# Attention scores in row-tiled float32r, with a planned order of steps, projections in token parts and zero products at both ends

### Which function is being tuned?

```python
x = L0_attn_x                                             # (4, 1024, 256)
x = x + layernorm(attention0(layernorm(x)))               # 16 heads of 16, causal
x = x + layernorm(experts(layernorm(x), topk_idx, topk_weight, ...))   # 16 experts, inner size 176
x = x + layernorm(attention1(layernorm(x)))               # 16 heads of 16, causal, position bias
x = x + layernorm(layernorm(x) @ binary(L1_ffn_weight).T + L1_ffn_bias)
# attention: softmax(q k^T * scale + mask [+ slope * (k - q)]) v, then a 256x256 output product
```

### Which lines change?

The six stacked bf16 blocks are gone. ScalarE rounds a projection to float32r and VectorE takes the remainder; TensorE then places both parts by products with a 0/1 matrix (`select`), 64 rows to a head, so that two heads stand in the upper and lower half of the rows, and the two engines copy the result to qT and kT. No row goes through DMA except the maxima and, in the second layer, the positions. Scores are made for pairs of heads by matmuls on 64 rows each, into two PSUM banks; the causal mask is added by TensorE for both uses, and VectorE and ScalarE read both banks in one instruction. The plan of the steps gives three slots of two banks to whichever step comes next. The second projection runs in parts of 4, 2 and 2 token tiles, the first part with its placing beside the experts. The experts have up to 11 chunks of weights under way. At the very start TensorE multiplies 27 blocks of zeros, and 30 before the linear stage. Further, the preparation of shares and biases and a half of the first normalisation stand earlier.

```diff
-Q_BLOCKS = [0, 1, 2, 0, 1, 0]
...
-QK_ROWS = 6 * HD
...
+def parts_of(layer):
+    return [Part(1, 0, CT), Part(0, MT_TILES, CT), Part(0, 0, MT_TILES)] if layer else [Part(u, 0, CT) for u in range(2)]
...
-IN_FLIGHT = 4
+IN_FLIGHT = 11
+FIRST_IN_FLIGHT = 4
...
+def pairs_together(columns):
+    return PAIRS if 2 * columns <= C else 1
...
+        offers = []
+        if turns:
+            start = c.transpose_start(turns[0][1])
+            offers.append((start, -2.0 if c.low[turns[0][1]] + BACK <= c.pe + 0.05 else 0.5, turns))
+        if maxima:
+            start, (cost, _) = c.slot_free(), c.maximum(maxima[0])
+            offers.append((start, c.dve - (start + cost + DRAIN) - EARLY_MAXIMA[layer], maxima))
+        if scores and scores[0][1] in c.rows and c.buffer_free(scores[0]) < NEVER:
+            start, (cost, _) = c.score_start(scores[0]), c.score(scores[0])
+            waits = max(c.act, c.buffer_free(scores[0])) - (start + cost + DRAIN)
+            offers.append((start, (waits - EARLY_SCORES[layer]) * SCORES_WEIGHT[layer], scores))
+        if values and c.values_start(values[0][1:]) < NEVER:
+            offers.append((c.values_start(values[0][1:]), VALUES_AT[layer] if len(values) <= VALUES_MOST else -1.5, values))
...
+        _, _, taken = min(offers, key=lambda offer: START_WEIGHT * (offer[0] - c.pe) + offer[1])
+        s = taken.pop(0)
+        c.step(s)
...
+def keep_busy(nc, t, bank, count):
+    zeros = t["idle_zeros"]
+    for _ in range(count):
+        nc.tensor.matmul(t["psum"][:, bank, :], zeros[:, 0:P], zeros[:, P:P + C], start=True, stop=True, skip_group_check=True)
...
+    def lower(dve, i):
+        m = order[i][1]
+        here = slice(0, width(i))
+        if i == 0:
+            dve.wait_ge(t["early_loaded"], 16 * len(early))
+        dve.wait_ge(rounded, i + 1)
+        nc.vector.scalar_tensor_tensor(parts[:, i % 3, 1, here].bitcast(F32R), psum[:, product_bank(i), here],
+                                       t["b_qk"][:, layer, m:m + 1], parts[:, i % 3, 0, here], ALU.add, ALU.subtract)\
+            .then_inc(low_done, 1)
...
+    def leave_second(dve, i):
+        m = order[i][1]
+        source = psum[:, select_bank(i, 1):select_bank(i, 1) + 2, 0:width(i)]
+        dve.wait_ge(selected, 2 * i + 2)
+        if m >= 2:
+            dve.wait_ge(t["select_made"], 1)
+            ins = nc.vector.tensor_scalar(rows_of(i, 1), source, t["ones_column"][:], None, ALU.add)
...
+    def leave_first(act, i):
+        m = order[i][1]
+        source = psum[:, select_bank(i, 0):select_bank(i, 0) + 2, 0:width(i)]
+        act.wait_ge(selected, 2 * i + 1)
+        if m >= 2:
+            act.wait_ge(t["select_made"], 1)
+            ins = nc.scalar.activation(rows_of(i, 0), source, ACT.Identity, bias=t["ones_column"][:])
+        else:
+            ins = nc.scalar.copy(rows_of(i, 0), source)
+        ins.then_inc(first_left, 1)
...
+    def round_high(act, i):
         m = order[i][1]
+        here = slice(0, width(i))
+        if i == 0:
...
+    def select(pe, i, a):
+        m = order[i][1]
+        bank, here = select_bank(i, a), slice(0, width(i))
+        earlier = [(j, b) for j in range(i + 1) for b in range(PAIRS) if (j, b) < (i, a) and select_bank(j, b) == bank]
+        pe.wait_ge(low_done, i + 1)
+        if i == 0:
+            pe.wait_ge(t["select_made"], 1)
+        if earlier:
+            pe.wait_ge(left[earlier[-1][1]], earlier[-1][0] + 1)
+        halves = [slice(ROWS * half, ROWS * half + ROWS) for half in range(2)]
+        for part, kind in enumerate((K_HIGH, K_LOW) if m >= 2 else (Q_HIGH, Q_LOW)):
+            for half in range(2):
+                last = nc.tensor.matmul(psum[:, bank + half, here],
+                                        t["select"][halves[half], a, kind].rearrange("p h b d -> p (h b d)").bitcast(F32R),
+                                        parts[halves[half], i % 3, part, here].bitcast(F32R),
+                                        start=part == 0, stop=part == 1 and layer == 0, skip_group_check=True)
+        if layer == 1:
+            if i == 0 and a == 0:
+                pe.wait_ge(t["pos_loaded"], 16 * 32)
+                pe.wait_ge(t["sizes"], DC + 2)
+            positions = t["pos_k" if m >= 2 else "pos_q"]
+            for half in range(2):
+                at = slice(ROWS * half, ROWS * half + 2 * POS_ROWS)
+                last = nc.tensor.matmul(psum[:, bank + half, here], t["place_positions"][at, 0 if m >= 2 else 1],
+                                        positions[at, m % 2, a, columns(i)],
+                                        start=False, stop=True, skip_group_check=True)
+        last.then_inc(selected, 1)
...
         if layer == 0:
+            pe.wait_ge(t["idle_zeros_set"], 1)
+            keep_busy(nc, t, 7, 27)
             pe.wait_ge(early_loaded, 16 * len(early))
...
+    def add_masks(s, per, width, here, table):
+        columns = here.stop - here.start
+        for part in range(2):
+            for half in range(2):
+                at = slice(ROWS * half, ROWS * half + ROWS)
+                nc.tensor.matmul(psum[:, slot_bank(s) + half, 0:per * width].rearrange("p (a c) -> p a c", a=per)[:, :, here],
+                                 t["eyes"][at, part],
+                                 table[at, part:part + 1, 0:columns].to_broadcast([ROWS, per, columns]),
+                                 start=part == 0, stop=False, skip_group_check=True)
...
+                masked, a0, per, j, k0, keys = maximum_units(layer, qc)[s[2]]
+                wait_for_slot(pe, s)
+                if masked:
+                    add_masks(s, per, keys, slice(keys - masked_keys(layer), keys), t["later_keys"][layer])
+                for a in range(a0, a0 + per):
+                    for half in range(2):
+                        last = nc.tensor.matmul(psum[:, slot_bank(s) + half, (a - a0) * keys:(a - a0 + 1) * keys],
+                                                qT[halves[half], g, qc, a, j * P:(j + 1) * P].bitcast(F32R),
+                                                kT[halves[half], g, a, k0:k0 + keys].bitcast(F32R),
+                                                start=not masked, stop=True, skip_group_check=True)
...
-                    pe.wait_ge(top_arrived[k % 2], 16 * (k // 2 + 1))
-                if e >= DEPTH:
-                    pe.wait_ge(scores_free, e - DEPTH + 1)
-                for h in range(h0, h0 + count):
-                    to = scores[:, e % DEPTH, (h - h0) * (q1 - q0):(h - h0 + 1) * (q1 - q0)]
-                    last = nc.tensor.matmul(to, kT[0:rows_max, g, kb // CT, h, kb % CT * P:(kb % CT + 1) * P], qT[0:rows_max, g, qc, h, q0 - qc * C:q1 - qc * C],
-                                            start=True, stop=not diagonal, skip_group_check=True)
-                    if diagonal:
-                        last = nc.tensor.matmul(to[:, 0:diagonal], t["ident_b"][:], t["unseen"][:, 0:diagonal],
-                                                start=False, stop=True, skip_group_check=True)
+                    pe.wait_ge(top_arrived[k % 2], 32 * (k // 2 + 1))
+                wait_for_slot(pe, s)
+                if diagonal:
+                    add_masks(s, per, q1 - q0, slice(0, diagonal), t["earlier_queries"])
+                for a in range(a0, a0 + per):
+                    for half in range(2):
+                        last = nc.tensor.matmul(psum[:, slot_bank(s) + half, (a - a0) * (q1 - q0):(a - a0 + 1) * (q1 - q0)],
+                                                kT[halves[half], g, a, kb * P:(kb + 1) * P].bitcast(F32R),
+                                                qT[halves[half], g, qc, a, q0 - qc * C:q1 - qc * C].bitcast(F32R),
+                                                start=not diagonal, stop=True, skip_group_check=True)
...
-                nc.scalar.activation(prob[:, v % PROBS, h0:h0 + count, 0:q1 - q0],
-                                     scores[:, e % DEPTH, 0:count * (q1 - q0)].rearrange("p (h q) -> p h q", h=count),
-                                     ACT.Exp).then_inc(scores_free, 1)
+                nc.scalar.activation(prob[:, v % PROBS, a0:a0 + per, :, 0:q1 - q0].rearrange("p a h q -> p h a q"),
+                                     psum[:, slot_bank(s):slot_bank(s) + 2, 0:per * (q1 - q0)]
+                                     .rearrange("p h (a q) -> p h a q", a=per),
+                                     ACT.Exp, scale=SCALE[layer]).then_inc(scores_free, 1)
...
-                diagonal, hs, j, _, keys = maximum_units(layer, qc)[s[2]]
-                if diagonal:
-                    for i, h in enumerate(hs):
-                        cols = bank[:, i * keys:(i + 1) * keys]
-                        last = nc.vector.tensor_tensor_reduce(
-                            cols, cols, t["mask_row"][:, layer, C - keys:C], 1.0, 2 * MASKED, ALU.add, ALU.max,
-                            accum_out=tops[:, k, 0, j, h:h + 1])
-                else:
```

(179 more changed lines are left out.)

636 lines of the change are left out of this document (335 added, 301 removed).

### Where does the old version spend its time?

The page is one execution under the profiler, slowest core; times in us unless marked ns, Lnnn a source line. Parts: engine busy times, 40 slices in busy tenths (PEclk is TensorE's granted clock), DMA queues, the critical chain, the costliest instruction groups (busy, mean ns, idle before and its releaser), DMA issues.

```text
span 459.3 us, 6001 instructions; the slowest of 8 cores (431.2 to 459.3 us)
## 1 busy us (share of the span) xinstructions
PE 370.5 (81%) x2073; PEld 186.0 (40%) x2073; DVE 272.8 (59%) x821; ACT 164.8 (36%) x328; POOL 96.8 (21%) x176
## 2 busy tenths in 40 slices
PE   0699599389799999899899929997775599899652
PEld 0455144134234233234668717675511244434431
DVE  1666978378878888204424712438859569931552
ACT  1244045146164656576210102212112346667111
POOL 1423124476051102312221100001202100000163
PEclk9988558658678888799999969999865779999957
DMA  7035976900000140100062852334543700000001
GB/s 201 25 87 156 165 182 117 224 30 17 4 17 1 40 138 10 51 15 2 18 175 78 153 80 74 100 111 94 136 117 83 145 1 1 2 2 2 0 1 46
DMA packets 29791, 33.29 MB, mean 72 GB/s; under 512 B 9758, under 2 KB 22750, under 8 KB 29743
## 3 DMA queue, kind: packets, MB, share of 16 engines
q1 hardware_dynamic: 21725, 25.27, 22.4%
q0 software_dynamic: 7424, 7.49, 8.2%
q10 hardware_dynamic: 612, 0.15, 0.1%
HBM read 23.62 MB, written 4.78 MB: 62 GB/s over the span
## 4 chain that ended last, share of the span: by engine, by line
PE 61%; DVE 17%; DMA 13%; ACT 3%; POOL 3%; issue 2%; SPq 0%; POOLq 0%; DVEq 0%
PE psum L968 12%; PE psum L954 11%; PE psum L935 10%; PE psum L1393 8%; PE psum L812 6%; DVE psum L1028 6%; DMA w_qkv<-in_w_in 5%; PE psum L1412 4%; DMA qT<-topT 3%; PE psum L1201 3%; DMA kT<-k_parts 2%; PE psum L957 2%; ACT prob L999 2%; DMA x<-in_x 2%; PE psum L826 2%
## 5 line engine op out<-in xcount | busy, mean ns | idle before, releaser
L999 ACT ACTIVATE prob<-psum 128x512 f32<-128x512 f32 (+3 forms) x240 | 120.0, 560 | 122.6 <-PE psum L957 94.4
L935 PE MATMUL psum<-kT,qT 96*128 96x512 bf16 (+5 forms) x288 | 96.7, 406 | 19.9 <-DVE tops L1028 9.7
L1028 DVE CUSTOM_DVE_ANT_0 psum<-psum,mask_row 128x256 f32<-128x256 f32 (+3 forms) x192 | 93.1, 543 | 30.6 <-PE psum L935 29.8
L954 PE MATMUL psum<-qT,kT 99*128 99x512 bf16 (+11 forms) x320 | 92.7, 353 | 10.4 <-DMA qT<-topT 8.3
L968 PE MATMUL psum<-prob,val 128*32 128x512 f32 (+7 forms) x640 | 70.0, 516 | 0.0
L1032 DVE TENSOR_REDUCE tops<-psum 128x1 f32<-128x512 f32 x96 | 62.0, 685 | 11.3 <-PE psum L935 10.2
L935 PEld LDWEIGHTS psum<-kT,qT 96*128 96x128 bf16 (+1 forms) x288 | 26.5, 108 | 84.9 <-DVE tops L1028 39.3
L954 PEld LDWEIGHTS psum<-qT,kT 99*128 99x128 bf16 (+1 forms) x320 | 33.0, 105 | 50.6 <-ACT prob L999 26.1
L957 PE MATMUL psum<-unseen,ident_b 128*128 128x128 bf16 (+1 forms) x256 | 48.7, 223 | 0.0
L415 POOL TENSOR_SCALAR shifted<-moments 128x1 f32<-128x1 f32 (+2 forms) x23 | 5.5, 241 | 167.6 <-DVE moments L402 167.2
L1393 PE MATMUL psum<-normT,w_qkv 128*128 128x256 f32 x128 | 32.7, 400 | 10.0 <-DMA w_qkv<-in_w_in 9.9
(11 more groups left out here) (102 smaller groups left out, 364.4 us busy)
## 6 DMA issues: line engine op xcount, KB each, us to landing
w_qkv<-in_w_in SPq DMA_DIRECT2D x16, 256.0 KB, 2.8
scratch<-in_w_down SPq DMA_DIRECT2D x22, 128.0 KB, 2.8
k_parts<-scratch POOLq DMA_DIRECT2D x9, 192.0 KB, 6.8
kT<-k_parts POOLq DMA_DIRECT2D x9, 192.0 KB, 5.1
w_qkv<-in_w_qkv SPq DMA_DIRECT2D x2, 768.0 KB, 10.4
kT<-scratch SPq DMA_DIRECT2D x24, 64.0 KB, 3.8
w_ffn<-in_w_in SPq DMA_DIRECT2D x6, 256.0 KB, 2.8
q_parts<-scratch SPq DMA_DIRECT2D x6, 192.0 KB, 7.8
```

Of the source, the lines that this page charges most:

```text
L935: last = nc.tensor.matmul(bank[:, i * keys:(i + 1) * keys], qT[0:rows, g, qc, h, j * P:(j + 1) * P], kT[0:rows, g, k0 // C, h, k0 % C:k0 % ...
L954: last = nc.tensor.matmul(to, kT[0:rows_max, g, kb // CT, h, kb % CT * P:(kb % CT + 1) * P], qT[0:rows_max, g, qc, h, q0 - qc * C:q1 - qc ...
L999: nc.scalar.activation(prob[:, v % PROBS, h0:h0 + count, 0:q1 - q0], scores[:, e % DEPTH, 0:count * (q1 - q0)].rearrange("p (h q) -> p h q ...
L1028: last = nc.vector.tensor_tensor_reduce(cols, cols, t["mask_row"][:, layer, C - keys:C], 1.0, 2 * MASKED, ALU.add, ALU.max, accum_out=tops ...
```

### How long did it take before?

| what | us |
|---|---|
| median of 3 runs | 452.17 |
| lowest and highest run | 450.89, 452.24 |
| span of the profiled execution, slowest core | 459.3 |
| spans of the 8 cores | 431.2 to 459.3 |
| its time up to 45: first projection | 45 |
| 45 to 212: first attention | 167 |
| 212 to 310: experts | 98 |
| 310 to 368: second projection, first maxima of the second attention | 58 |
| 368 to 422: rest of the second attention | 54 |
| 422 to 459: output product, linear stage | 37 |

### What did the forecast say?

In the first attention DMA of stacked rows, then TensorE, bound the kernel; VectorE would bind after. Gains of 37, 18 and 24 us, ends give or take 2, make 79 of 459, scaled some 78: 374 us, range 350 to 402.

### Faster or slower?

Change in run time: -9.6%.

| | us |
|---|---|
| before: median, lowest and highest of 6 runs | 451.53, 448.97 to 452.5 |
| after: median, lowest and highest of 6 runs | 409.08, 406.01 to 414.8 |
| ratio, 95% interval | 0.904, 0.8985 to 0.9095 |
| profiled span after, slowest core (core 1); all cores | 409.4; 395.1 to 409.4 |

The kernel is 42 us faster. That is the direction forecast, but the gain is about half of the 78 us in the prediction, and the time lies 7 us above its range. The ratio compares only executions in which no die of the chip ran visibly longer at a lower clock.

A forecast was written before the change was run, and what follows sets the result against it.

The forecast's parts named there:

- First attention: First layer's attention, first maxima ahead and last exponents behind: 125 us, ending near 175 instead of 212, 37 us earlier.
- the score products: First attention, two heads side by side: query-side products (96.7 us) and their twins by key should about halve.
- The mask products: Causal mask products on TensorE: should shrink from 48.7 us.
- VectorE was to bind: First attention after the change: VectorE binds, with maxima at 140 us in all instead of 182, some 95 in the first layer.
- Experts: Expert stretch: load waits of 12.3 us and about 10 us; deeper loading should give back 18 us.
- Second layer: Stretch from 310 to 422 us: without the row transfer, from 112 us to about 88, 24 us gained.
- Ends: Ends of the kernel: give or take 2 us.
- the first projection: Before the first attention: now holds the placing products and their copies, ending near 50 us instead of 45.
- The rival: Score products: 64-row float32r products do not overlap, 0.63 us each against 0.41; about 520 us; slower had chance 0.05.

### Why the forecast had the direction right and the size wrong

**What made it faster.** The main cause is that TensorE makes the scores of two heads side by side on 64 rows each. The score products of the first attention went from 117.8 us (on a core at clock 0.86) to 74.3 (at 0.95), the stretch from 172 to 130 us on the slowest core. With only the products for the exponents put on one set of 64 rows, the stretch took 153 us instead of 130 and the kernel 436 us instead of 397 on cores that kept their clock (median of the slowest core 464.7). In the timelines, at full clock, a pair of products of 512 columns takes 0.50 us side by side and 0.72 us on one set of rows. The Trainium skill, "TensorE: Matmul & The Clock Gate", section "Part 3: Packing small matmuls — row/col tiling", says that products in different row groups run concurrently; the trace agrees, with these 0.50 us for two.

The second cause is that no rows are moved by DMA: the kernel before, with that traffic taken away and zeros in place of the rows, took 436.8 us instead of 452, and in the profiled executions its cores lay within 3 us of each other instead of 28. The zeros could have raised the clock by themselves; that was not told apart. This cause is a matter of the slowest core: on the fastest core before, at clock 0.91 in the first attention, that stretch took 152 us, so 22 of the 41 us were gained there, and the other 20 or so are what the slowest core, with its clock at 0.66 and 0.77, had lost beside it. The third cause is VectorE: with the old price of the masked maxima put into the new kernel it took 432.1 us, 13 us more on cores at kept clock. The prices are not to be added, since TensorE and VectorE share the path: 39 and 15 and 13 us are more than the 42 gained.

**First attention: right in sum, not in its parts.** Of the 79 us forecast between the slowest cores 50 came: the experts fell short by 20 and the second layer by 18, and the start and the end gave 9 more than was said. The forecast made the first attention 42 us shorter and let it end 37 us earlier; it became 41 us shorter on the slowest core and ended 40 earlier. But the score products did not halve, as was said; they fell by 37%, of which a part is the clock (0.86 to 0.95). Side by side against one set of rows, the pair of products came out 1.4 times as fast (0.72 and 0.50 us). The Trainium skill, "TensorEngine Tiling (Array Packing)", section "Theoretical Speedup", gives up to 2x for a dimension of at most 64; the 1.4 lies within that. The mask products grew, from 48.7 to 57.6 us over the kernel, where they were to shrink. VectorE was to bind, and it does not bind alone: on core 2 after the change (397 us), from 80 to 160 us, VectorE is busy 66 us and TensorE 72:

```profile
80.00:160.00 80.00, 72.31 (x745) 32.27 (x744) 66.23 (x81) 52.40 (x60) 15.14 (x29) 1.00 0.17 43
```

The gain not foreseen was the clock: 0.95 in this stretch against 0.65 and 0.81 on the slowest core before. It filled what the products missed, so that the sum agrees is in part luck.

**Experts: the step that failed first.** The forecast counted load waits of 12.3 and about 10 us and gave back 18. The waits did go: one of 1.6 us is left. But the stretch took 92.1 us against 90.3. Two things were wrong. The waits were read from the chain, whose pieces also hold time in which TensorE still worked on earlier products. TensorE itself stood idle for loads only 9.9 us before, 9.0 of them in the one long wait, and 12 us for any reason. Its waits before the change (us in total, times, longest), then the stretch:

```profile
PE psum L1393 <- DMA w_qkv<-in_w_in: 9.9, 2, 9.0
...
218.00:308.00 90.00, 78.14 (x335) 57.54 (x332) 33.68 (x90) 13.41 (x29) 10.40 (x17) 0.94 0.42 99
```

And the change puts the first part of the second layer's projection there, some 19 us of TensorE work (transposes, projection, values, placing products) against some 5 before. TensorE's busy time in the stretch rose from 78 to 88 us, and its idle time fell from 12 to 3: the new work took all that the waits gave back. The forecast priced the waits, too high, and not the work that would fill them.

**Second layer: the step that failed next.** It was to fall by 24 us. From 121 us on the slowest core before, it fell by 6 on the slowest core after (core 1) and by 17 on core 2. Of the difference, 11.5 us are the clock in its projection: the same instructions took 34 us on core 1 and 22.5 on core 2. Why core 1 had the lower clock stays open. Core 1, 280 to 290 us, then core 2 in the same stretch:

```profile
280.00:290.00 10.00, 9.32 (x32) 6.24 (x32) 2.17 (x5) 1.64 (x3) 0.00 (x0) 0.50 0.01 2
...
280.00:290.00 10.00, 9.32 (x68) 6.62 (x66) 4.02 (x8) 4.09 (x9) 0.00 (x0) 1.00 0.04 9
```

The other loss is on both. Before, VectorE took the first maxima between the products of the projection; now they begin behind it, so the attention starts empty. The chain of waits on core 1 (start, us, what) shows it:

```profile
305.69 11.42 DVE tops L1134 x10
317.93 3.39 DVE tops L1134 x3
...
322.29 1.93 DMA qT<-topT
```

From the first maxima product (305.1) to the first exponent (325.2) VectorE works most of the time and TensorE mostly waits: 20 us. Putting early maxima back was not tried, so that this would regain them is not shown.

**Ends.** For the first projection 5 us more were forecast, and 1.6 came; for the end, two microseconds either way, and it took 6 us less. The zero products are a small part of that: without them the end took 25.1 us instead of 23.7 (29.5 before), and the kernel 410.4 us. What the rest is stays open.

**The rival.** That 64-row float32r products would not overlap, at about 520 us, did not come true: two take 0.50 us. Forced not to overlap, with the clock falling as well, the kernel took 610.

### What carries over to other kernels?

Two products of 64 rows that use the two halves of the array can cost well under two on one half (here 0.50 against 0.72 us), and the way to price this is to put one kind of them on one half and to read the length of the stretch, as the busy time of neighbouring lines moves with it. When a change takes away waits, read them as idle time of the engine that binds and not as pieces of the chain (here 10 us and not 22), and look at what work moves into the space: here 10 us more of TensorE's work took all of it. A transfer that holds TensorE up may be paid again by a lower clock in the work after it, and on some cores only: here 0.77 on the core that fell behind and 0.95 on the one that did not. That the transfer caused this is likely, from the run without it, but not shown apart from its zeros.

### What did the runs show of the hardware?

- The granted clock did not follow TensorE's busy time alone. With all score and mask products on the upper 64 rows it was 0.50 (1.2 GHz) from 100 to 150 us on core 0 although TensorE was busy for all 50 us; with both halves used it was 0.95 over the first attention, where TensorE was busy 117 of 133 us.
- With less work the clock was lower, in the one profile there is: without the mask products, it was 0.69 and 0.58 from 47 to 80 us on cores 0 and 5, and 0.79 from 80 to 130 on core 5. With them it was 0.79 in the first window and 1.00 in the second, on both cores.
- Cores with the same instructions differ by the clock: 34 and 22.5 us for one projection, at 0.60 and 1.00 on two cores of one die.
- Zero products lifted the clock at the end (0.98 against 0.81 from the last values product on) and bought 1.4 us there; the median did not show it.
